# An LSTM and a GRU on one core: the GRU's recurrent products as two column tiles each

## The diff under test

The three recurrent f32 products of the GRU (r, z and hh) go through a new helper. It issues a product as two, with 64 columns of the weights and 64 output partitions each, and the same 32 moving columns. The semaphore is raised by the second.

```diff
+            def mm_cols(out_, lhsT, rhs):
+
+                for c in range(0, P, 64):
+                    last = nc.tensor.matmul(out_[c:c + 64, :], lhsT[:, c:c + 64], rhs, start=False, stop=False,
+                                            skip_group_check=True)
+                return last
...
-                    mm(r_cols(g), gU[:, 0, :], g_cols(g - 1)).then_inc(r_pre, 1)
+                    mm_cols(r_cols(g), gU[:, 0, :], g_cols(g - 1)).then_inc(r_pre, 1)
                     if g % 2 == 0:
                         gru_x(g // 2, 1)
-                    mm(z_cols(g), gU[:, 1, :], g_cols(g - 1)).then_inc(z_pre, 1)
+                    mm_cols(z_cols(g), gU[:, 1, :], g_cols(g - 1)).then_inc(z_pre, 1)
...
                     pe.wait_ge(rh_ready, g)
-                    mm(hh_cols(g), gU[:, 2, :], RH[:, g % 2, :]).then_inc(hh_pre, 1)
+                    mm_cols(hh_cols(g), gU[:, 2, :], RH[:, g % 2, :]).then_inc(hh_pre, 1)
```

## The program it belongs to

```python
# LSTM, step t:  a = x_t @ Wx + b + h @ Wh;  i,f,o = sigmoid(a[:3]);  g = tanh(a[3])
#                c = f*c + i*g;  h = o*tanh(c);   x1_t = x_t + h
# GRU, step t (vz, vr, vh: cond @ C_* + b_*):
z = jax.nn.sigmoid(xzt + h @ U_z + vz)
r = jax.nn.sigmoid(xrt + h @ U_r + vr)
hh = jnp.tanh(xht + r * h @ U + vh)
h_new = (1.0 - z) * h + z * hh
# out_t = x1_t + h_new
```

## The kernel as it stood

| what | before |
|---|---|
| median of 3 runs (lowest to highest) | 87.65 us (87.47 to 87.86) |
| the profiled execution: time, span, granted clock | 87.68 us, 85.9 us, 0.96 |
| TensorE matmul, busy | 77.8 us (91%), 1074 instructions |
| TensorE weight load, busy | 71.5 us (83%), 1074 instructions |
| VectorE, ScalarE, busy | 54.7 us (64%), 44.4 us (52%) |
| chain that ended last | PE 80%, DMA 6%, SyncE's queue 5%, VectorE 2% |

### Its profile

How to read it: one execution, slowest core, us unless ns; L and a number is a source line. 1 busy time by engine, 2 the same in 40 slices (tenths; PEclk the granted TensorE clock), 3 DMA queues, 4 the chain that set the end, 5 groups by cost and what they waited for, 6 DMA issues and landing times.

```text
span 85.9 us, 2844 instructions
## 1 busy us (share of the span) xinstructions
PE 77.8 (91%) x1074; PEld 71.5 (83%) x1074; DVE 54.7 (64%) x315; ACT 44.4 (52%) x209; POOL 10.6 (12%) x30
## 2 busy tenths in 40 slices
PE   5795299999999999999999999999999999999930
PEld 1164189989999999999999999999999998977510
DVE  0435736467777877776687778777867787774330
ACT  1532536357656756664666466646664646462300
POOL 5960301001001010101010101010101010101000
PEclk9999955589999999999999999999999999999999
DMA  0899700000000000000001000100010001000101
GB/s 0 220 246 194 113 0 0 8 0 4 0 11 0 3 27 8 0 18 12 8 0 31 4 8 0 31 8 0 0 31 8 4 0 38 0 0 5 30 0 31
DMA packets 4417, 2.36 MB, mean 27 GB/s; under 512 B 1252, under 2 KB 4100, under 8 KB 4404
## 3 DMA queue, kind: packets, MB, share of 16 engines
q1 hardware_dynamic: 3732, 1.97, 10.7%
q0 software_dynamic: 96, 0.20, 1.0%
q10 hardware_dynamic: 576, 0.02, 0.4%
HBM read 1.66 MB, written 0.52 MB: 25 GB/s over the span
## 4 chain that ended last, share of the span: by engine, by line
PE 80%; DMA 6%; SPq 5%; DVE 2%; issue 1%; ACT 1%
PE lstm_ps L466 27%; PE rh_ps L466 26%; PE z_ps L466 12%; PE idle_ps L490 6%; DMA gC<-in_L_cond_C_dram 6%; PE y_ps L466 3%; PE y_ps L629 2%; SPq L208 2%; PE y_ps L554 2%; PE z_ps L473 1%; SPq L211 1%; SPq L204 1%; SPq L206 0%; SPq L205 0%; ACT hh L323 0%
## 5 line engine op out<-in xcount | busy, mean ns | idle before, releaser
L466 PE MATMUL lstm_ps<-H_part,Wh_part 128*128 128x32 f16 x620 | 20.6, 178 | 0.0
L466 PEld LDWEIGHTS lstm_ps<-H_part,Wh_part 128*128 128x128 bf16 x620 | 19.6, 97 | 0.5 <-issue 0.3
L490 PE MATMUL idle_ps<-busy 128*128 128x320 bf16 (+1 forms) x47 | 15.7, 361 | 0.0
L466 PE MATMUL rh_ps<-X,gW 128*128 128x64 f32 x64 | 13.9, 300 | 0.1
L353 DVE SCALAR_TENSOR_TENSOR vu<-gates 128x64 f32<-128x64 f32 x32 | 7.6, 238 | 9.4 <-ACT gates L307 8.9
L256 POOL TENSOR_TENSOR X<-X,H 128x64 f32<-128x64 f32 x16 | 5.3, 329 | 62.7 <-DVE H L353 32.3
L307 ACT ACTIVATE gates<-lstm_ps 128x128 f32<-128x128 f32 x32 | 8.9, 277 | 7.9 <-PE lstm_ps L466 6.2
L466 PE MATMUL rh_ps<-G,gU 128*128 128x32 f32 x62 | 11.8, 272 | 0.1
L466 PE MATMUL z_ps<-G,gU 128*128 128x32 f32 x62 | 11.6, 269 | 0.0
L323 ACT ACTIVATE hh<-rh_ps 128x32 f32<-128x32 f32 x32 | 6.3, 198 | 9.9 <-PE rh_ps L466 9.9
L466 PE MATMUL lstm_ps<-X,Wx_s 128*128 128x128 f32 x56 | 11.4, 308 | 0.0
(11 more groups left out here) (74 smaller groups left out, 109.2 us busy)
## 6 DMA issues: line engine op xcount, KB each, us to landing
out_dram<-y_rows SPq DMA_DIRECT2D x8, 64.0 KB
x_rows<-in_x_dram SPq DMA_DIRECT2D x4, 112.0 KB, 4.8
Wx_raw<-in_L_cond_Wx_dram SPq DMA_DIRECT2D x1, 256.0 KB, 3.4
Wh_raw<-in_L_cond_Wh_dram SPq DMA_DIRECT2D x1, 256.0 KB, 5.0
x_rows<-in_x_dram SPq DMA_DIRECT2D x1, 64.0 KB
gU_raw<-in_L_cond_U_r_dram POOLq DMA_DIRECT2D x1, 64.0 KB, 3.9
gU_raw<-in_L_cond_U_z_dram POOLq DMA_DIRECT2D x1, 64.0 KB, 4.3
gU_raw<-in_L_cond_U_dram POOLq DMA_DIRECT2D x1, 64.0 KB, 5.3
```

Of the source, the lines that this page charges most:

```text
L466: return nc.tensor.matmul(out_, lhsT, rhs, start=False, stop=False, skip_group_check=True)
L490: return nc.tensor.matmul(bank_[:, 0:cols], busy[:, :].to_broadcast([P, P]), busy[:, :].to_broadcast([P, cols]), start=True, stop=True, sk ...
```

## A guess before measuring

The prediction took two loops without slack (GRU, LSTM) and a nearly full in-order TensorE as the bound. It added 2 x 0.03 x 31 slots, 1.9 us, to the time before, giving 89.6 us, range 86.6 to 97.0.

## Measured

Slower: a run takes 9.4% more time than it did.

With the change the kernel takes 95.83 us (94.84 to 96.04, 10 runs) against 87.41 us (86.62 to 87.96, 10 runs) before: a ratio of 1.094, 95% interval 1.090 to 1.099. It is 8.4 us slower by the medians and 8.2 by the ratio.

A forecast was written before the change was run, and what follows sets the result against it.

The forecast's parts named there:

- Direction: Whole kernel: forecast slower, at 89.6 us; chances 0.49 for slower, 0.17 for within 0.5%, 0.34 for faster.
- the path: TensorE, in order and 91% busy: time added to products in the GRU's loop, which has no slack, lands on the end.
- the sum: GRU's loop: two products, r and hh, at 0.03 us each over 31 slots, 1.9 us added to the kernel.
- The term for the change of column use: Each tiled GRU product: two extra load and matmul pairs, with the column-use change before and after, add about 0.03 us.
- the much worse case: TensorE's array empties at each change between full and half width: some 0.1 us, four to six times a slot, over 10 us.
- The tiles one after the other: Recurrent GRU products: four half loads follow one another and take 0.21 us again, as the two whole loads did.
- No slack: GRU and LSTM recurrences: both loops fit the slot of about 2.06 us almost exactly, with a full TensorE between them.
- The limit on a gain: If tiles overlap (product about 0.11 us), the LSTM's loop still sets 2.06 us less at most 0.05: about 86.9 us.

## Review

### Why the prediction had the direction right and the size wrong

Forecast was 89.6 us, 1.9 us slower, with a range up to 97.0; measured were 95.83 us, 8.4 us slower than before. The main cause: TensorE pauses for some 0.1 to 0.2 us whenever it changes between products that use all 128 columns of the array and products that use 64, and the change brought four to six such changes into each slot of about 2.06 us. With the input product of z moved behind the recurrent one, so that 30 of these changes fall away and the instructions stay the same, the kernel took 92.21 us instead of 95.83.

- **Direction: right; the path: in part.** The prediction said that an in-order TensorE with hardly a gap sets the time, so that what is added to it lands on the end. After the change the chain of work that ended last is 89% TensorE, and a ready operand has to wait for its turn (in one slot RH is ready at 53.52 us and its product loads at 53.95). But the sum counted only r and hh, as the products in the GRU's loop from h to RH and back. The pauses around z count as well: the 3.6 us that came back with the 30 changes were all beside z.
- **The term for the change of column use: mis-sized, and this is the step that failed.** It was put, with two extra pairs of a load and a matmul, at 0.03 us a product. That was the pace of the LSTM's bf16 products, which were called narrower but use all 128 columns, and so show nothing of a change of width. Measured, leaving half width costs 0.13 us (a step of 0.24 us from load to load instead of 0.11), and entering it 0.12 us behind a product with 32 moving columns, 0.14 behind 64 and 0.20 behind 128; a lone tiled product behind 64 columns pays 0.27 us, nine times the term. The case that the prediction set aside as much worse, a pause at each change, is the one that came. The range held the measured time, but by its width: no sum of the prediction leads there, and the much worse case, at over 10 us, lay beyond its upper end.
- **The tiles one after the other: wrong.** The sum took four half loads to need the 0.21 us of two whole ones. Two tiles take 0.11 us from start to start. They overlap: with both halves sent to the same tile the step was 0.23 us and the kernel took 105.3 us. The overlap gives back about 0.10 us a product, some 9 us over the 93 products, and so hides a large part of what the pauses cost.
- **No slack: nearly right.** With only the filler at half width, two changes, 0.22 us together, lengthened the slot by 0.17 us (2.23 against 2.06), as 0.05 us of a wait for G went first. That kernel took 91.92 us.
- **The limit on a gain: right in kind.** The prediction said that with overlapping tiles the LSTM's loop would still hold the time near 86.9 us (the 0.05 us a slot that it allowed would give 86.1). With every f32 product of the slots in two tiles, which leaves two changes a slot, it took 86.40 us, with the LSTM's loads 0.05 us behind H_part.

The steps of a slot show where the time went, load to load. In an even slot (an input product stands between r and z) three steps lead into half width. They take 0.36, 0.37 and 0.36 us, and took 0.26, 0.22 and 0.23 before: 0.38 us more. The two steps from there back to an input product stay nearly level (0.24 each against 0.21 and 0.26), because the narrow product saves about what its pause costs. The stretches around the LSTM's products add up to 0.02 less; together that is the 0.37 us by which the slot is longer (2.44 against 2.07). In an odd slot (z follows r) two steps lead in, each 0.42 us against 0.29 and 0.26, z behind r saves 0.10, and the rest adds 0.03: 0.22 us (2.28 against 2.06).

In the profiled executions, the 28 slots from the LSTM's third to its last take 65.88 us after the change and 57.91 before, 7.97 more. The stretch ahead of them is 0.50 us shorter after the change (to 16.65 us, before to 17.15), and the one behind them 0.13 longer; together that is the 7.6 us between the spans. Before, TensorE was granted half its clock (0.50, the level of 1.2 GHz) from 12 to 16 us, after it had been busy for only 0.30 of the 2 us from 8 to 10; after the change it had all of it (2.4 GHz) until 80 us. The clock does not decide the time here: seven runs of the kernel before took 86.77 to 87.97 us at mean granted clocks of 0.957 to 0.995, in no order.

The Trainium skill, TensorEngine Tiling (Array Packing), Key Properties, says that changing the tiling mode drains TensorE. The trace agrees as far as it shows a pause of some 0.1 to 0.2 us at each change. The same section of the Trainium skill says that different tiles can load weights and multiply in parallel. The trace agrees: the step is 0.11 us with two tiles and 0.23 with the same tile twice.

### What to carry to other kernels

Price column tiles by the number of changes of width they bring into TensorE's stream, and not by the instructions: here a lone tiled f32 product saved 0.10 us and paid some 0.27 us for the way in and out. Tile neighbours together or not at all, by moving products that may change places or by tiling the ones between. Grouping r and z alone was not enough (1.055 of the time before); tiling every f32 product of the slots brought it back to about the time before (0.986). Before that, look for the loop that sets the time when TensorE is faster; here it left some 1.4%.

### What the runs showed of the hardware that had not been expected

The pause on the way into half width grows with the moving columns of the full-width product ahead: 0.12 us behind 32, 0.14 behind 64, 0.20 behind 128 columns. These are the steps from load to load (0.34, 0.36 and 0.42 us) less the 0.22 us after which a whole product would follow; the 0.34 is from the kernel before with only its filler at half width, from hh's load to the filler's. This fits an array that finishes the work in it before it goes on; that reading was not tested by itself. The pause comes with f32 products beside f32 products as well as with a single bf16 filler between others, so it isn't one of the data type. No line names it: in the groups it shows as idle time before the loads of which the releaser explains only a part (3.9 us, of which 1.3 on VectorE), and in the timeline as a longer step from load to load.
